# Edge softmax on one core: weights for six slots in three PSUM banks, messages multiplied in place

## The edit

`psW` gives way to `psB`: two areas of three PSUM banks, each for the weights of a whole block. One `times_h` covers six slots (1536 columns). In `messages` its result goes back to the same banks, and the product with exponents reads it there and writes `prod`; only then, behind a drain, is `w_free` raised. TensorE makes a block's weights under one wait, the first block of a phase waits until all earlier blocks are free, and the order of weights and sums in TensorE's program differs. A second set of transposes (`late_transposes`) is for more windows than this graph has.

```diff
-        psW = ctx.enter_context(nc.psum_tensor("psW", [128, 2, 1024], F32))
+        psA = ctx.enter_context(nc.psum_tensor("psA", [128, 7 * 512], F32))
+        psW = psA[:, 0:2048].rearrange("p (h n) -> p h n", h=2)
+        psB = psA[0:GP, 0:2 * BLK * IO].rearrange("p (r n) -> p r n", r=2)
...
-            def weights(c0, q, h, at0):
-                pe.wait_ge(m["w_free"], at0 + (h + 1))
-                for j in range(HALF):
-                    last = nc.tensor.matmul(psW[0:GP, h % 2, j * IO:(j + 1) * IO], efT[:, q, h * HALF + j, 0:GP],
-                                            wst[:, c0:c0 + IO], start=True, stop=True)
-                last.then_inc(m["w_ready"], 1)
+            def weights(c0, q, b, at0, nh):
+                pe.wait_ge(m["w_free"], at0 + max(b + 1, 2))
+
+                def half(h):
+                    for j in range(HALF * h, HALF * (h + 1)):
+                        last = nc.tensor.matmul(psB[:, b % 2, j * IO:(j + 1) * IO], efT[:, q, b * BLK + j, 0:GP],
+                                                wst[:, c0:c0 + IO], start=True, stop=True)
+                    return last
+
+                if b < MINB:
+                    half(1)
+                else:
+                    with pe.If(nh > 2 * b + 1):
+                        half(1)
+                half(0).then_inc(m["w_ready"], 1)
...
-                    for h in range(2, NHW):
-                        if h < MINH:
-                            weights(0, q, h, tb * 4)
+                    for b in range(2, NBW):
+                        for h in range(2 * (b + OWN - 2), 2 * (b + OWN - 1)):
+                            with pe.If(prev > h):
+                                exp_sums(1 - q, h)
+                        if b < MINB:
+                            weights(0, q, b, tb * 2, nh)
                         else:
-                            with pe.If(nh > h):
-                                weights(0, q, h, tb * 4)
-                        if h == 2:
-                            with pe.If(prev > 0):
-                                last_sums(prev)
-                        late = 2 * OWN + h - 3
-                        if 2 * OWN <= late < NHW:
-                            with pe.If(prev > late):
-                                exp_sums(1 - q, late)
+                            with pe.If(nh > 2 * b):
+                                weights(0, q, b, tb * 2, nh)
...
-                    for h in range(2):
-                        weights(IO, q, h, tb * 4 + nb * 2)
+                    for b in range(2):
+                        weights(IO, q, b, tb * 2 + nb, nh)
                     pe.wait_ge(m["sum_read"], k + 1)
                     nc.tensor.matmul(psS[0:GP, :], ident[0:GP, 0:GP], carry, start=True, stop=False)
...
+                    for b in range(NBW - 1):
+                        if b + 2 < NBW:
+                            if b + 2 < MINB:
+                                weights(IO, q, b + 2, tb * 2 + nb, nh)
...
+                        with pe.If(nb > b + 1):
+                            pe.wait_ge(m["q_ready"], tb + (b + 1))
+                            prod_sums(b, 0)
+                            prod_sums(b, 1)
+                            prod_free()
+                            if b < OWN:
+                                exp_sums(q, 2 * b)
+                                exp_sums(q, 2 * b + 1)
...
-                        for h in range(2):
-                            weights(0, 1, h, tb * 4 + nb * 4)
+                        for b in range(2):
+                            weights(0, 1, b, tb * 2 + nb * 2, None)
                     pe.wait_ge(m["q_ready"], tb + nb)
                     prod_sums(nb - 1, 0)
+                    with pe.If(nh % 2 < 1):
+                        prod_sums(nb - 1, 1)
+                    prod_free()
...
-                    def messages(b, halves=2):
-                        n = halves * HALF
+                    def messages(b, n=BLK):
                         dve.wait_ge(m["q_free"], tb + b + 1)
                         par = (b % RING) * (BLK * IO)
-                        for s in range(halves):
-                            times_h(prod[:, ds(par + HALF * s * IO, HALF * IO)].rearrange("p (s c) -> p s c", c=IO), b, s,
-                                    th * 2 + nh + b * 2, 3 - halves)
+                        times_h(block(b, n), b, n, tb * 2 + nb)
                         V.drain().then_inc(m["h_free"], 1)
                         dve.wait_ge(m["exp_done"], tb + b + 1)
-                        pr = prod[:, ds(par, n * IO)]
-                        V.tensor_tensor(pr, pr, score[:, q, ds(b * BLK, n), :].rearrange("p s c -> p (s c)"),
-                                        ALU.mult).then_inc(m["q_ready"], 1)
+                        V.tensor_tensor(prod[:, ds(par, n * IO)].rearrange("p (s c) -> p s c", c=IO), block(b, n),
+                                        score[:, q, ds(b * BLK, n), :], ALU.mult).then_inc(m["q_ready"], 1)
+                        V.drain().then_inc(m["w_free"], 1)
```

More of the change, by code:

```diff
@@ L204, in build @@
         ft = sb("ft", [GP, D])
-        psW = ctx.enter_context(nc.psum_tensor("psW", [128, 2, 1024], F32))
+        psA = ctx.enter_context(nc.psum_tensor("psA", [128, 7 * 512], F32))
+        psW = psA[:, 0:2048].rearrange("p (h n) -> p h n", h=2)
+        psB = psA[0:GP, 0:2 * BLK * IO].rearrange("p (r n) -> p r n", r=2)
         psS = ctx.enter_context(nc.psum_tensor("psS", [128, 512], F32))
-        psT = ctx.enter_context(nc.psum_tensor("psT", [128, 12, 128], F32))
+        psT = psA[:, 2048:3584].rearrange("p (a n) -> p a n", n=128)
         loop_ps = psT[0:PN, :, :].rearrange("p a n -> p (a n)")[:, 0:C * D]
         mnew = psT[0:GP, 8:10, :].rearrange("p a n -> p (a n)")
+        spare = psA[0:KE, 3328:3584].bitcast(BF16).rearrange("k (j n) -> k j n", n=GP)
         psTb = psT[:, :, :].rearrange("p a n -> p (a n)").bitcast(BF16).rearrange("p (t s n) -> p t s n", t=3, n=128)
@@ L303, in put_out @@
                 for t in range(NT):
-                    sp.wait_ge(m["efT_sb"], w * NT + (t + 1 + 2))
+                    if bufs is early_out:
+                        sp.wait_ge(m["efT_sb"], w * NT + (t + 1 + 2))
+                    else:
+                        sp.wait_ge(m["efT_sb"], w * (2 * NT) - (CAP * NT - 2 * t - 4))
                     sp.dma_start(slot[:, 8 * t * GP:8 * (t + 1) * GP], bufs[:, t % NB, :, :].rearrange("k j n -> k (j n)")).then_inc(m[f"out{t % NB}"], 16)
@@ L597, in transposes, with late_transposes @@
                     last.then_inc(m["efT_ps"], 1)
+            def late_transposes(w):
+                pe.wait_ge(m["split_done"], w + 2)
+                pe.sem_inc(m["passed"], 1)
+                for u in range(2 * NT):
+                    pe.wait_ge(m["efT_sb"], w * (2 * NT) - (CAP * NT - u - 2))
+                    for j in range(4):
+                        last = nc.tensor.transpose(spare[:, j, :], efs[:, 4 * u + j, :], identb[0:GP, 0:GP])
+                    last.then_inc(m["efT_ps"], 1)
             with pe.Fori(0, pairs) as i:
@@ L618, in prod_sums @@
                                      start=False, stop=False)
[L620 to L623, removed]
             def prod_free():
@@ L631, in _ @@
             pe.wait_ge(m["ef_in0"], 16)
-            for h in range(2):
-                weights(0, 0, h, 0)
+            for b in range(2):
+                weights(0, 0, b, 0, None)
             with pe.Fori(0, pairs) as i:
@@ L655, in _ @@
-                    with pe.If(prev > NHW - 1):
-                        exp_sums(1 - q, NHW - 1)
+                    for b in range(2, NBW):
[4 more added lines that the diff above has]
+                            weights(0, q, b, tb * 2, nh)
+                        else:
+                            with pe.If(nh > 2 * b):
+                                weights(0, q, b, tb * 2, nh)
@@ L657, in _ @@
+                    for h in range(2 * (NBW + OWN - 2), NHW):
+                        with pe.If(prev > h):
+                            exp_sums(1 - q, h)
                     with pe.If(prev > 0):
                         close_sums()
-                    for h in range(2):
-                        weights(IO, q, h, tb * 4 + nb * 2)
+                    for b in range(2):
+                        weights(IO, q, b, tb * 2 + nb, nh)
                     pe.wait_ge(m["sum_read"], k + 1)
                     nc.tensor.matmul(psS[0:GP, :], ident[0:GP, 0:GP], carry, start=True, stop=False)
[L663 to L666, removed]
-                            else:
[L668 to L678, removed]
@@ new lines, in _ @@
+                    for b in range(NBW - 1):
+                        if b + 2 < NBW:
+                            if b + 2 < MINB:
+                                weights(IO, q, b + 2, tb * 2 + nb, nh)
+                            else:
+                                with pe.If(nb > b + 2):
+                                    weights(IO, q, b + 2, tb * 2 + nb, nh)
```

(46 more changed lines are left out.)

## The program it belongs to

```python
def _L1_gnn_ref(feat, efeat, W_msg, b_msg, W_attn, b_attn, src, dst):
    w_m = (efeat @ W_msg + b_msg).reshape(E, in_f, -1)
    w_a = (efeat @ W_attn + b_attn).reshape(E, in_f, -1)
    h_src = feat[src][:, :, None]
    e1 = w_m * h_src
    e2 = w_a * h_src
    seg_max = jax.ops.segment_max(e2, dst, num_segments=N)
    ex = jnp.exp(e2 - seg_max[dst])
    denom = jax.ops.segment_sum(ex, dst, num_segments=N)
    attn = ex / denom[dst]
    ft = jax.ops.segment_sum(e1 * attn, dst, num_segments=N)
    return ft.sum(axis=1)
```

## Baseline

| what | before |
| --- | --- |
| median of 3 runs | 5648.25 us (5642.86 to 5648.53) |
| profiled execution | 5647.95 us, span 5646.3 us |
| VectorE busy, whole span | 3162.7 us (56%) |
| TensorE busy, whole span | 2827.3 us (50%) |
| 4500 to 5000 us: VectorE, TensorE, GpSimd busy | 450.94, 397.12, 403.98 us |
| the same stretch: granted TensorE clock | 0.89 |
| products with h (L1321), scores and messages | 565 + 565 operations, 951 ns each |
| product with exponents (L1365) | 294 operations, 1696 ns |
| subtraction of the maximum (L1352) | 294 operations, 1685 ns |
| running maximum in the loop (L1337) | 171 operations, 1758 ns |

### Profiler output for the unedited kernel

One profiled execution on the slowest core, in us unless ns is written; L12 is line 12 of the kernel. 1 busy time (PEld: TensorE's weight loads), 2 busy tenths in 40 slices (PEclk: granted clock), 3 DMA queues, 4 the chain that ended last, 5 costly groups with the idle time before them and its releaser, 6 DMA issues.

```text
span 5646.3 us, 60348 instructions
## 1 busy us (share of the span) xinstructions
PE 2827.3 (50%) x13551; PEld 1970.3 (35%) x13552; DVE 3162.7 (56%) x3357; ACT 1783.6 (32%) x2364; POOL 4160.2 (74%) x3716
## 2 busy tenths in 40 slices
PE   4641111111111110101777787878777777878887
PEld 1111111111111010100555555555555555555555
DVE  4412221211111111122788888898889898998896
ACT  5654443433333332322222222222222222222222
POOL 5437777777777777777777777877888788888881
PEclk9555555555555555555888898888889898998888
DMA  8962222222121111111111111111111111111110
GB/s 280 355 212 55 50 47 47 44 50 41 41 41 41 41 41 33 38 30 36 24 31 31 31 23 32 26 29 24 31 23 25 30 23 23 23 27 20 22 23 10
DMA packets 195088, 289.43 MB, mean 51 GB/s; under 512 B 72685, under 2 KB 129532, under 8 KB 189817
## 3 DMA queue, kind: packets, MB, share of 16 engines
q1 hardware_dynamic: 71264, 216.42, 12.0%
q0 software_dynamic: 122976, 56.97, 8.9%
q10 hardware_dynamic: 818, 15.72, 0.8%
HBM read 131.06 MB, written 170.00 MB: 53 GB/s over the span
## 4 chain that ended last, share of the span: by engine, by line
POOL 33%; PE 24%; issue 16%; DVEq 12%; DVE 11%; DMA 2%; POOLq 2%; ACT 0%; ACTq 0%; SPq 0%
POOL gath L393 28%; PE psS L613 10%; PE psS L617 9%; DVEq L1362 6%; PE psW L607 4%; DVE stage L1365 3%; DVE stage L1321 3%; DVEq L1328 2%; POOL arena L348 1%; POOL info_dram L362 1%; POOL h_dram L454 1%; POOL efraw L400 1%; DVEq L1291 1%; DVEq L1321 1%; DVE work L938 1%
## 5 line engine op out<-in xcount | busy, mean ns | idle before, releaser
L393 POOL DMA_INDIRECT gath<-h_dram,hidx x1695 | 2175.5, 1283 | 536.5 <-issue 492.4
L393 POOL DMA_INDIRECT gath<-table,blkidx x1648 | 1581.7, 960 | 502.2 <-issue 501.6
L596 PE MATMUL psT<-identb,stage 128*100 128x128 bf16 x2400 | 288.2, 304 | 1929.5 <-DVEq L1176 1869.3
L617 PE MATMUL psS<-stage,ident 128*128 128x256 f32 (+1 forms) x3390 | 951.2, 436 | 230.2 <-DVE stage L1365 225.1
L596 PEld LDWEIGHTS psT<-identb,stage 128*100 128x100 bf16 x2400 | 248.0, 192 | 1970.4 <-issue 1878.9
L934 DVE TENSOR_REDUCE work<-work 128x48 f32<-128x768 f32 x50 | 47.6, 953 | 1541.2 <-ACT work L788 1541.2
L617 PEld LDWEIGHTS psS<-stage,ident 128*128 128x128 f32 x3390 | 714.8, 219 | 416.3 <-DVE stage L1365 256.0
L613 PE MATMUL psS<-arena,ident 128*128 128x256 f32 x3390 | 813.7, 381 | 0.0
L871 ACT ACTIVATE arena<-arena 128x1536 f32<-128x1536 f32 (+1 forms) x294 | 421.4, 1433 | 1239.7 <-DVE arena L1352 1239.7
L607 PE MATMUL psW<-wst,stage 100*128 100x256 bf16 x3390 | 559.3, 288 | 199.5 <-DVE arena L1321 95.3
L613 PEld LDWEIGHTS psS<-arena,ident 128*128 128x128 f32 x3390 | 606.9, 190 | 77.0 <-issue 2.2
(11 more groups left out here) (244 smaller groups left out, 2501.4 us busy)
## 6 DMA issues: line engine op xcount, KB each, us to landing
efT_ring<-arena SPq DMA_DIRECT2D x300, 200.0 KB
stage<-efT_ring SPq DMA_DIRECT2D x50, 1200.0 KB
table<-arena SPq DMA_DIRECT2D x128, 460.0 KB, 6.9
table<-stage SPq DMA_DIRECT2D x64, 460.0 KB, 7.2
gath<-h_dram,hidx POOLq DMA_INDIRECT x1695, 2.5
gath<-table,blkidx POOLq DMA_INDIRECT x1648
efp<-in_edge_attr ACTq DMA_DIRECT2D x1, 12890.6 KB, 48.7
table<-arena SPq DMA_DIRECT2D x4, 345.0 KB
```

What stands on the lines that cost most here:

```text
L393: pool.indirect_dma_start(out=gath[:, q, s, :], out_offset=None, in_=rows, in_offset=bass.IndirectOffsetOnAxis(ap=idx[:, q, s:s + 1].bitca ...
L596: last = nc.tensor.transpose(psTb[0:KE, t % 2, j, 0:GP], efs[:, 8 * t + j, :], identb[0:GP, 0:GP])
L617: nc.tensor.matmul(psS[0:GP, IO:2 * IO], ident[0:GP, 0:GP], prod[:, ds((b % RING) * (BLK * IO) + s * IO, IO)], start=False, stop=False)
```

## Forecast, written ahead of the run

VectorE was taken as the limit in the edge stage, the last 2950 us. The terms -35 - 78 + 62 + 43 = -8 us gave 5640 us, from 5648.25, with a range of 5590 to 5695 us.

## Measured

Run time went up by 2.4%.

The changed kernel takes 5781.06 us (median of 4 runs, 5775.52 to 5784.0) where the kernel before takes 5648.39 us: a ratio of 1.0238, 95% interval 1.0226 to 1.0251, or 133 us slower. The forecast was 5640 us, with 5590 to 5695 us as its range. The profiled execution took 5780.32 us, span 5778.5 us against 5646.3 us before.

The account below looks back on a forecast made before the run.

Parts of the forecast that it names:

- Two 768-column products made one of 1536: Edge stage, both phases: one 1536-column operation replaces a product pair, saving some 0.065 us, 542 times: -35 us.
- The message phase no longer waits for the third block's weights: Message phase: TensorE makes block b+2's weights before the sums of b, removing VectorE's 1.50 us wait: -78 us.
- Weights of a window's first block late: Window start: block 0's weights wait until the last block is done, 0.85 us more, 50 times: +43 us.
- The new drain: Behind the product with exponents: lost overlap 0.09 us and gap 0.13 us, about 0.21 us, 294 times: +62 us.
- The strongest way to slower: Behind every block: drain stops VectorE's sequencer, exposing loop branch and register work, 0.45 us not 0.21: about 5710 us.

## Review

### Why the prediction was wrong

The forecast was 5640 us, 8 us faster; the kernel took 5781 us, 133 us slower. The main cause is one instruction: the drain that the change puts behind the product with exponents, to raise `w_free`. With that drain alone taken out of the changed kernel (TensorE learning of the free banks from the semaphore that the product raises itself), the kernel took 5634.7 us, 24 us less than the kernel before beside it; with a bare drain alone put into the kernel before, in the same place, that kernel took 5787.1 us, 128 us more. In both kernels with the drain VectorE stands idle ahead of the subtraction for 134 us in all, in the kernel before and in the changed one without the drain for 0.0 us. The two traces name the mechanism: the drain holds VectorE's queue until the product has ended, and only then do the loop's branch and register instructions run, with the engine empty.

Step by step:

- **Two 768-column products made one of 1536, -35 us forecast.** Right. A round of the score loop, product and running maximum, went from 3.58 us to 3.51 or 3.52 us, and with the new drain left out of the changed kernel VectorE was busy for 3128.3 us, 34.4 us less than before.
- **The message phase no longer waits for the third block's weights, -78 us forecast.** Right: VectorE's idle time ahead of the message products fell from 97.2 to 21.5 us, and it is 21.5 us too in the changed kernel without the drain, so it does not come of VectorE being later. In the changed kernel's trace TensorE makes a third block's weights at 4024.73 us and the sums behind them; before, it made them only at 4028.04 us, behind twelve sums of messages and twelve of exponents. No run changed this order alone.
- **Weights of a window's first block late, +43 us forecast.** Right in kind, a little small: idle ahead of the score products rose from 124.8 to 185.2 us, +60 us, of which the wait for TensorE is +54 us (91.5 to 145.4 us). With the new drain gone and the message products back in SBUF, so that a block's banks are free again before the product with exponents, the idle time was 142.8 us: most of the rise goes with the late release.
- **The new drain, +62 us forecast, 0.21 us a block. This is the step that failed.** The price was read off the drains that the kernel had: 0.08 to 0.09 us of overlap lost and a gap of about 0.13 us. But behind those drains stands an operation that needs little or nothing from the queue. Behind the new one stands the loop over the blocks: the gap is 0.34 to 0.37 us at the loop's entry (50 times), 0.58 to 0.60 us at a turn (171 times) and 0.63 to 0.69 us where the loop ends ahead of a half block (23 times). That makes 133.9 us of idle time in 244 gaps; the other 50 of the 294 drains stand ahead of a window's start. The overlap lost shows in VectorE's busy time, 3148.8 us with the drain and 3128.3 us without it, 20.5 us (0.084 us, 244 times). The term is about 154 us in place of 62. Taking the drain out gave 157 us back.
- **Left out: the address of the product with exponents.** Its operands changed, and its address computation now stands behind the first drain of the block, the one that raises `h_free`; a register instruction of 0.11 to 0.13 us stands in the queue ahead of the product, the gap there went from 0.13 to 0.28 us and the idle time from 43.1 to 77.5 us, +34 us. In the first block of each window, where the program knows the address, the gap is 0.12 us in the changed kernel too (50 times). With the message products back in the SBUF ring the idle time was 42.6 us again.

With the measured sizes the sum is -34.4 - 75.7 + 60.4 + 154.4 + 34.4 = +139 us, for 133 measured. The strongest way to slower that the forecast named was this one, a drain that exposes the loop's work, at 0.45 us a block and 5710 us. The reason was right and the size again too small (0.60 us at a turn and 0.08 us of overlap; 154 us where 294 times 0.45 us are 132), and it had neither the address term nor the full size of the late weights. It should have been the likeliest case: the operation that the drain stands ahead of is the loop's first.

### What to carry to other kernels

Price a drain by what the engine's queue has to do behind it, not by the drains that are there: here 0.12 to 0.14 us with nothing between, 0.28 us with an address computation, 0.31 to 0.37 us at a loop's entry, 0.54 to 0.67 us at a turn of the loop, all hidden when no drain stands there and the operations are 1.7 us long. If a drain is there only to raise a second semaphore, let the consumer wait on the one that the operation raises itself; here that turned +133 us into -24 us. And where many terms of opposite sign nearly cancel, the forecast is as good as the worst-sized of them: the one that is paid once per block, 244 times here, deserves the closest look.

### What the runs showed of the hardware that was not expected

The gathers on GpSimd got faster by the change, though nothing on GpSimd was touched: 1283 ns mean before, 1086 ns after, 1086 ns in the changed kernel without the new drain, 1289 ns with the message products also back in SBUF, and 1219 ns in the kernel before with a bare drain added. The timeline of the kernel with the message products back in SBUF shows which VectorE operation it is. L1347 is the product with h, L1387 the product with exponents:

```profile
4056.20 1.75 DVE L1347 TENSOR_TENSOR stage<-psA,gath  x1
...
4056.99 0.94 POOL L401 DMA_INDIRECT gath<-h_dram,hidx  x1 [0.30 <-issue]
...
4058.09 1.76 DVE L1387 TENSOR_TENSOR stage<-stage,arena  x1
...
4058.23 2.43 POOL L401 DMA_INDIRECT gath<-h_dram,hidx  x1 [0.31 <-issue]
...
4060.97 0.94 POOL L401 DMA_INDIRECT gath<-h_dram,hidx  x1 [0.30 <-issue]
```

A gather beside an operation with one input in PSUM takes 0.94 us; one that starts 0.14 us after the start of the product with both inputs in SBUF takes 2.43 us and ends 0.81 us after it. The whole traces say the same. In the changed kernel 1274 of the 1695 gathers run beside a 1536-column operation that reads an input from PSUM, and the longest of them takes 0.98 us; 225 run beside one with both inputs in SBUF (the running maximum), and 209 of these take more than 1.2 us. Of the gathers beside the product with exponents 249 of 291 took more than 1.2 us before, none of 355 after. With the message products in PSUM the same product reads one input from there, and the gathers of a message phase are 0.94 us, one after another. By the Trainium skill, "SBUF — State Buffer", section "Who interferes with whom", a VectorE instruction with two SBUF inputs contends with a GpSimd instruction that reads SBUF; the traces agree, by these counts. The held gathers take back part of what is gained by moving the message products back to SBUF: the gathers take 2185 us against 1841 us, and the index computation waits 59 us longer for GpSimd. Whether another difference between those two kernels adds to that wait was not tried.
